# Attention's weighted sums: one batch of four heads in four strips per group, with four units of exponentials buffered

## What was changed

The products are issued once for each group, for all four heads, each head in its own strip and the four strips in turn. In the loop over g they stand where the products of unit 2g - 1 stood, for group g - 1, and the last group's come after the loop. `pt` holds four units instead of two, so the exponentials of unit u wait for the group two before. The semaphore `pv` counts groups. To make room, `ots` shares the memory of `ht1`.

```diff
-        pt = sb("pt", [P, 2, 4, S])
+        pt = sb("pt", [P, 4, 4, S])
...
-        ots = sb("ots", [P, S])
...
+        ots = ht1
...
-                pool.wait_ge(s["pv"], 2 * HG)
+                pool.wait_ge(s["pv"], HG)
...
-                    if u >= 2:
-                        act.wait_ge(s["pv"], u - 1)
+                    if u >= 4:
+                        act.wait_ge(s["pv"], u // 2 - 1)
...
-                        nc.scalar.activation(pt[:, u % 2, 2 * k:2 * k + 2, :].rearrange("p n k -> p (n k)"),
+                        nc.scalar.activation(pt[:, u % 4, 2 * k:2 * k + 2, :].rearrange("p n k -> p (n k)"),
...
-                act.wait_ge(s["pv"], 2 * HG)
+                act.wait_ge(s["pv"], HG)
...
-                def products(u):
-                    g, jp = u // 2, u % 2
-                    pe.wait_ge(s["pt"], 2 * u + 2)
-                    if u == 0:
+                def products(g):
+                    pe.wait_ge(s["pt"], 4 * g + 4)
+                    if g == 0:
                         pe.wait_ge(s["split"], 2 * HG)
                     for t in range(T):
-                        for k in range(2):
-                            j = 2 * jp + k
+                        for j in range(HJ):
+                            u = 2 * g + j // 2
                             last = nc.tensor.matmul(U[j * STRIP:(j + 1) * STRIP, g // 2 * S:(g // 2 + 1) * S], value_weights(t, g, j),
-                                                    pt[:, u % 2, 2 * k + t, :], start=(g % 2 == 0 and t == 0),
+                                                    pt[:, u % 4, j % 2 * 2 + t, :], start=(g % 2 == 0 and t == 0),
                                                     stop=(g % 2 == 1 and t == T - 1), skip_group_check=True)
                     last.then_inc(s["pv"], 1)
...
                     if g >= 1:
-                        products(2 * g - 1)
+                        products(g - 1)
...
                     if g < HG - 2:
                         scores(2 * g + 5)
-                    products(2 * g)
-                products(2 * HG - 1)
+                products(HG - 1)
```

## The program it belongs to

```python
norm = 1.0 / np.sqrt(KEY_DIM)                      # KEY_DIM = 8
Q = jnp.einsum('bsd,hdk->hbsk', q, W_query)
K = jnp.einsum('bsd,hdk->hbsk', q, W_key)
V = jnp.einsum('bsd,hdv->hbsv', q, W_val)
scores = norm * jnp.einsum('hbqk,hbnk->hbqn', Q, K)
attn = jax.nn.softmax(scores, axis=-1)
heads = jnp.einsum('hbqn,hbnv->hbqv', attn, V)
out = jnp.einsum('hbqv,hve->bqe', heads, W_out)
```

## Where the time went without the edit

| what | value |
|---|---|
| time, median of 3 executions | 124.39 us (124.35 to 125.11) |
| profiled execution, span of its slowest core (3) | 123.6 us |
| spans of cores 0, 3, 4, 7 | 122.9, 123.6, 121.2, 123.1 us |
| spans of cores 1, 2, 5, 6 | 118.6, 117.9, 118.1, 117.6 us |
| mean granted TensorE clock, cores 0, 3, 4, 7 | 0.861, 0.876, 0.873, 0.868 |
| the same, cores 1, 2, 5, 6 | 0.906, 0.934, 0.934, 0.942 |
| busy in core 3: TensorE, VectorE, ScalarE, GpSimd | 105.6, 72.9, 52.4, 55.2 us |
| exponentials of the attention (line 810) | 16 activations, 8.9 us busy |
| weighted sums (line 1024) | 64 records, 11.9 us busy |

### Profiler output for the unedited kernel

How to read it: one execution, slowest core, us unless ns; L and a number is a source line. 1 busy time by engine, 2 the same in 40 slices (tenths; PEclk the granted TensorE clock), 3 DMA queues, 4 the chain that set the end, 5 groups by cost and what they waited for, 6 DMA issues and landing times. The chain is left out here.

```text
span 123.6 us, 1833 instructions; the slowest of 8 cores (117.6 to 123.6 us)
## 1 busy us (share of the span) xinstructions
PE 105.6 (85%) x660; PEld 85.0 (69%) x660; DVE 72.9 (59%) x172; ACT 52.4 (42%) x111; POOL 55.2 (45%) x57
## 2 busy tenths in 40 slices
PE   6849999659999999989965999997978919999960
PEld 6739786445564654778955889996768918779960
DVE  0480799997232299959995516549456945471140
ACT  4523374810633064724961328634044073349200
POOL 8299338995250096048483174586065420000000
PEclk9999995555555599999998559999999999999999
DMA  2999998100000000000000000000000000000001
GB/s 87 181 278 300 341 322 314 35 0 0 0 0 0 0 0 5 3 3 0 0 0 0 5 0 0 0 3 0 5 0 0 0 3 0 0 5 0 0 0 42
DMA packets 2315, 5.97 MB, mean 48 GB/s; under 512 B 257, under 2 KB 1154, under 8 KB 2306
## 3 DMA queue, kind: packets, MB, share of 16 engines
q1 hardware_dynamic: 2162, 5.72, 15.5%
q10 hardware_dynamic: 144, 0.13, 0.3%
HBM read 5.72 MB, written 0.13 MB: 47 GB/s over the span
## 5 line engine op out<-in xcount | busy, mean ns | idle before, releaser
L356 POOL TENSOR_TENSOR moe_lo<-moe,moe_hi 128x1152 fp32r<-128x1152 f32 (+1 forms) x6 | 15.1, 2537 | 11.5 <-DVE moe_hi L466 7.8
L810 ACT ACTIVATE pt<-ps_lc 128x512 f32<-128x512 f32 x16 | 8.9, 596 | 15.9 <-PE ps_lc L1012 15.9
L371 POOL TENSOR_TENSOR aw_lo<-moe,aw_hi 128x512 fp32r<-128x512 f32 (+1 forms) x7 | 8.4, 1208 | 9.7 <-ACT aw_hi L890 9.7
L1024 PE MATMUL ps_u<-pt,vaug 128*32 128x256 f32 x64 | 11.9, 510 | 0.2 <-ACT pt L810 0.2
L974 PE MATMUL ps_sq<-ones 128*128 128x128 f32 x60 | 11.0, 345 | 1.0 <-DVE ones L512 1.0
L974 PEld LDWEIGHTS ps_sq<-ones 128*128 128x128 f32 x60 | 10.1, 252 | 1.7 <-DVE ones L512 1.0
L446 DVE TENSOR_REDUCE mx<-ps_sq 128x4 f32<-128x1024 f32 x8 | 9.8, 1219 | 1.9 <-PE ps_sq L990 1.9
L283 PE MATMUL ps_sq<-h_hi,moe_hi 128*128 128x256 f32 x34 | 10.7, 314 | 0.0
L286 PE MATMUL ps_sq<-h_lo,moe_hi 128*128 128x256 f32 x34 | 10.5, 308 | 0.0
L284 PE MATMUL ps_sq<-h_hi,moe_lo 128*128 128x256 f32 x34 | 10.4, 306 | 0.0
L890 ACT ACTIVATE aw_hi<-moe 128x512 fp32r<-128x512 f32 (+1 forms) x9 | 5.4, 607 | 9.4 <-DVE moe L589 7.7
(11 more groups left out here) (314 smaller groups left out, 266.3 us busy)
## 6 DMA issues: line engine op xcount, KB each, us to landing
moe<-in_moe SPq DMA_DIRECT2D x5, 576.0 KB, 12.3
late<-in_late SPq DMA_DIRECT2D x1, 768.0 KB, 13.2
mods<-in_mods SPq DMA_DIRECT2D x1, 640.0 KB, 6.7
moe<-in_moe SPq DMA_DIRECT2D x1, 384.0 KB, 15.7
mid<-in_mid SPq DMA_DIRECT2D x1, 337.5 KB, 7.4
qkv<-in_qkv SPq DMA_DIRECT2D x1, 193.5 KB, 3.4
first<-in_first SPq DMA_DIRECT2D x1, 129.0 KB, 3.5
x<-in_x ACTq DMA_DIRECT2D x1, 128.0 KB, 3.7
```

The source lines that it names most:

```text
L356: nc.gpsimd.tensor_tensor(chunk(moe_lo, c), chunk(moe, c), chunk(moe_hi, c).bitcast(F32), ALU.subtract).then_inc(s["moe_lo_p"], 1)
L371: nc.gpsimd.tensor_tensor(aw_lo[:, u % AW, 0:n], aw[:, u % AW, 0:n], aw_hi[:, u % AW, 0:n].bitcast(F32), ALU.subtract).then_inc(s["aw_lo"], 1)
L810: nc.scalar.activation(pt[:, u % 2, 2 * k:2 * k + 2, :].rearrange("p n k -> p (n k)"), LC[:, k * 512:(k + 1) * 512], ACT.Exp, scale=ATTN_S ...
L1024: last = nc.tensor.matmul(U[j * STRIP:(j + 1) * STRIP, g // 2 * S:(g // 2 + 1) * S], value_weights(t, g, j), pt[:, u % 2, 2 * k + t, :], s ...
```

## Measured

The kernel now needs 3.7% more time.

The kernel takes 129.26 us (median of 4 executions, 128.95 to 130.05) against 124.75 us before: a ratio of 1.037, 95% interval 1.030 to 1.044. In the profiled execution (130.05 us) the slowest core is core 1 with a span of 128.2 us.

The account below looks back on a forecast made before the run. TensorE, at half its clock, was taken to set the attention's pace. The saving of 4.9 us less 0.8 (waiting), 1.5 (low clock) and 0.2 (last group) left 2.4 us: 122.0 us predicted, between 119.0 and 125.0 us.

Parts of the forecast that it names:

- Four strips run side by side as two do: In the attention's products: four strips beside each other instead of two, so a group costs what a unit cost before.
- Three units' products, 4.9 us of TensorE time, removed ahead of the last exponentials: In the attention: three groups end before the last exponentials, two at half clock, one at full; 2 x 1.92 + 1.06 us removed.
- 0.8 us of new waiting: In the attention: a unit's shifted scores now meet the exponentials of the unit before, costing 0.8 us.
- The last group's products take 1.06 us, perhaps 0.2 us more: At the attention's end: the last group still waits for the last exponentials, then takes about 1.06 us; 0.2 us subtracted.
- What follows is reached while the clock is still low, 1.5 us more: Work following the saving is reached earlier, at low clock: about 1.5 us more for work that had run at full clock.
- Later stages shift as a whole: Behind the attention: stages move as a whole, no size given; their own dips of the clock may move either way.
- The strongest way to the other side: Attention: strips save nothing and last eight matmuls add 1.06 us, or thinner work holds clock low; about 125.5 us, slower 0.15.

## Afterwards

### Why the prediction was wrong

The main cause is the clock that TensorE is granted. The kernel went from 124.75 to 129.26 us, and with four strips at work it is low in two places. In the attention the change makes TensorE's work shorter and lets it wait for the exponentials and the maxima instead, and the clock then stays at 0.50 until the attention is over: between 25 and 50 us six of eight cores had a mean clock of 0.50, where the kernel before had 0.57 to 0.83. And in the experts stage, where no instruction was changed, the clock fell in all eight cores, in three before. Issuing the products two strips at a time, with the new place and buffers kept, brought the clock of 25 to 50 us back to 0.69 to 0.82 and the time from 129.3 to 126.3 us; filling the wait of the experts stage with unread matmuls took it from 129.3 to 124.4 us.

The Trainium skill has the behaviour in "TensorE: Matmul & The Clock Gate", section "What's actually happening": "the default state is throttled, and activity releases the throttle". The traces agree in part. Behind TensorE's wait of 2.3 to 3.7 us for the second group's maxima the clock is 0.50 in every core of both kernels (in some it had fallen at 17 to 19 us already), and with that wait filled the kernel before had 0.89 to 1.00 in all eight cores between 25 and 45 us, and took 118.5 to 119.1 us. The changed kernel with the same fill lost the clock again in all eight. But in the kernel before TensorE was busy through all of 27.5 to 42.5 us in every core, and four cores still had a mean clock of 0.50 to 0.57 there, so being busy by the records does not settle when the clock rises.

Point by point:

- Four strips run side by side as two do: right. Sixteen records took 1.94 us, eight had taken 1.92 us. The Trainium skill's page "TensorEngine Tiling (Array Packing)", section "Key Properties", says that tiles work independently of each other, and the trace agrees.
- Three units' products, 4.9 us of TensorE time, removed ahead of the last exponentials, less 0.8 us of new waiting: right in kind, and the waiting was put too low. Up to the last group's shifted scores the changed kernel took 14.85 us in a core that stayed at half clock and the kernel before 18.85 us: 4.0 us arrive of the 5.8 us that three units cost at half clock. The longest new wait there was 0.83 us as forecast, with 0.2 us twice beside it.
- At full clock much less arrives. With the first wait filled, so that both ran at full clock, the same stretch took 10.05 against 10.52 us: three units cost only 3.2 us there, and 1.9 us of new waits on ScalarE and VectorE stand against them.
- The last group's products take 1.06 us, perhaps 0.2 us more: they took 1.94 us in all eight cores, as the clock was still at 0.50, and waited 1.23 us for the exponentials, 0.25 us before.
- What follows is reached while the clock is still low, 1.5 us more: this is the step that failed. It was sized as if the clock came up at the same moment as before. It did not come up in the attention at all in six cores, so that these ended it at 48.0 to 50.0 us; before, four cores had ended it at 44.9 to 45.9 us and four at 46.8 to 50.3 us. In the mean of the cores the attention ended 1.1 us later and the stretch behind it grew from 8.0 to 9.3 us: 2.4 us lost by then, where 2.4 us were to be gained. The lower clock and the new waits, 2.5 us in the sum, thus cost about 7 us (an estimate, 4.9 us of saving plus 2.4 us of loss).
- Later stages shift as a whole, their own dips of the clock put at nothing since they may move either way: the second step that failed. The experts stage went from 29.3 to 31.5 us in the mean of the cores, 2.2 us, as the clock fell there in all eight.
- The strongest way to the other side named thinner work that holds the clock low longer. That was the mechanism that came in the attention, but slower was given a chance of 0.15 and a time of 125.5 us, and the loss was 4.5 us. The other half of it, in the experts stage, stood in no term.

The loss in the experts stage is not a consequence of the low clock in the attention: with the products two strips at a time that clock was back, and the experts stage still lost it in all eight cores and took 31.1 us. Why the same wait of 2.5 us costs the clock in three cores of one kernel and in all eight of another stays open.

What the time is not: it is not any one idle wait in the loop. With the two late ones filled the kernel took 129.1 and 129.2 us. Nor is it TensorE's work in the loop alone: the kernel before without its unread matmuls there took 124.8 us, no more than with them, though the mean over its cores grew from 119.4 to 121.2 us. Why two more matmuls in the second pass helped by 1 us only (128.2 us), and why the clock of the changed kernel rose at about 32 us in two cores, to fall again, and at 50 to 52 us in the other six, stays open, as does the exact share of the two stages. An argument, not shown: where the waits fall against the moments at which the clock is set differs from core to core and from kernel to kernel.

### What to carry to other kernels

A saving on TensorE has to be priced at both clocks, and then asked what it leaves behind: if it turns TensorE from the engine that others wait for into one that waits, the clock may fall and take back more than was saved, also in stages behind it. Look at the granted clock of every core, not at the slowest alone, and at the long waits ahead: here eleven unread matmuls in a wait of 2.3 to 3.7 us took the kernel before from 124.9 us to between 118.5 and 119.1 us, more than the 4.9 us that the strips were to take off TensorE. And where the time is that of the slowest of eight cores, look at the mean over the cores as well: without the unread matmuls in the loop the kernel before took 124.8 us as ever, and the mean over its cores grew by 1.8 us.

### What was not expected of the hardware

- The order in which a program names strips doesn't matter for whether they run together: listed two by two, four strips still took 1.95 us for sixteen records. With the unread matmuls put in between, each pair took its own 1.9 us.
- The same program's cores differ in the clock by more than this change does: 0.57 to 0.83 between 25 and 50 us, with spans of 117.6 to 123.6 us.
- Unread matmuls in the experts stage's wait of 2.5 us, 2.2 us of TensorE time, were worth 4.9 us in the changed kernel.
- The kernel before took 122.1 to 122.6 us in four of eight executions on one chip, in which no core was above 120.7 us, and 124.5 to 125.3 us in the other four, in which one to three cores took 122.4 to 123.5 us. On the other chip all 26 executions beside these experiments had at least one core of 122.5 us or more.
- TensorE was busy for all of 27.5 to 42.5 us in each core of the kernel before, and the granted clock in that time was 0.50 in some cores and up to 0.80 in others.
